# Attention pairs in a decoder layer: both heads' probabilities transposed together, two pairs back, and the weighted values moved to the keys' bank

## What was changed

Both heads' probabilities are transposed in one row of eight transposes right behind the scores, and for pair s-2 in place of s-1; the exponentials therefore write two alternating buffers (`prob[j % 2]`, `rsum[j % 2]`). The weighted values of pair s-2 go to the second bank of psW, behind the keys of pair s+1 once these are copied, and the output projection in a step is that of pair s-3; psT holds transposed probabilities alone. Their split into high and low parts stands at the head of the next step on both engines, ahead of the minima on VectorE. Around it the order shifts: the quarters of the upper value half are projected in steps 2 to 5, the normalized rows are transposed ahead of the output projection, into one bank of psT and one of psW, the two halves k of a query/key product are taken in the order 1, 0, the residual is added in step 2, the first group's lower value half is projected in steps 0 and 1 and no longer ahead of them, and the end of the attention is reordered for the longer pipeline. In the experts' stage the weight offset of a tile is read behind the transposes of the tile two ahead, no longer in front of them.

```diff
+        Z_MIXED = ((1, psT[:, 0, :]), (0, psW[:, 0, :]))
+        Z_FIRST = ((1, psW[:, 0, :]), (0, psT[:, 0, :]))
+        Z_IN_T = ((1, psT[:, 0, :]), (0, psT[:, 1, :]))
+        Z_IN_W = ((1, psW[:, 0, :]), (0, psW[:, 1, :]))
+
+        def z_transposes(pe, g, halves):
             pe.wait_ge(z_done, (g + 1) * TPG)
-            for k in range(KT):
+            for k, bank in halves:
                 for t in range(TPG):
-                    mm = nc.tensor.transpose(banks[:, k, t * P:(t + 1) * P], z[:, t, k * P:(k + 1) * P], ident[:])
+                    mm = nc.tensor.transpose(bank[:, t * P:(t + 1) * P], z[:, t, k * P:(k + 1) * P], ident[:])
                 mm.then_inc(zT_mm, 1)
...
-            prob = ab("prob", [P, TPG * 2, P])
+            prob = [ab(f"prob{n}", [P, TPG * 2, P]) for n in range(2)]
             psums = ab("psums", [P, TPG * 2])
-            rsum = ab("rsum", [P, TPG * 2])
+            rsum = [ab(f"rsum{n}", [P, TPG * 2]) for n in range(2)]
             pT = ab("pT", [P, 2, GT])
-            oT = [ab(f"oT_{n}", [P, 2, TPG, P], F32R) for n in ("hi", "lo")]
+            oT = [ab(f"oT_{n}", [P, TPG, P], F32R) for n in ("hi", "lo")]
...
+            V_AT = 2
+            ZT_AT = PAIRS - 2
...
                 def pT_copy(s):
-                    act.wait_ge(pT_mm, 2 * s - 1)
+                    act.wait_ge(pT_mm, 2 * s + 1)
                     nc.scalar.activation(pT[:, 0, :], psT[:, 0, :], ACT.Copy).then_inc(pT0_copied, 1)
 
-                def oT_split(s, parity):
-                    act.wait_ge(oT_mm, s)
-                    nc.scalar.activation(flat(oT[0][:, parity, :, :]), psT[:, 1, :], ACT.Copy).then_inc(oT_hi, 1)
-
-                def step(G, j, after, depth=2):
+                def oT_split(s):
+                    act.wait_ge(oT_mm, s + 1)
+                    nc.scalar.activation(flat(oT[0][:]), psW[:, 1, :], ACT.Copy).then_inc(oT_hi, 1)
+
+                def step(G, j, after, depth=3):
 
                     s = G * PAIRS + j
+                    if depth > 2:
+                        oT_split(s - 3)
                     if depth > 1:
-                        oT_split(s - 1, j % 2)
-                    if depth > 0:
-                        pT_copy(s)
+                        pT_copy(s - 2)
...
                     for i in range(2):
                         act.wait_ge(min_done, 2 * s + i + 1)
-                        if depth > 0:
-                            act.wait_ge(pT_mm, 2 * s + i - 1)
+                        if i == 0 and depth > 1:
+                            act.wait_ge(pT_mm, 2 * (s - 1))
                         for n in range(i * TPG, (i + 1) * TPG):
-                            e = nc.scalar.activation(prob[:, n, :], flat(psS[:])[:, n * P:(n + 1) * P], ACT.Exp,
+                            e = nc.scalar.activation(prob[j % 2][:, n, :], flat(psS[:])[:, n * P:(n + 1) * P], ACT.Exp,
                                                      bias=nmin[:, n:n + 1], scale=-1.0, accum_out=psums[:, n:n + 1])
                         e.then_inc(exp_done, 1)
...
                 first_hi(Q)
-                z_split_hi(act, 0, psW)
+                z_split_hi(act, 0, Z_FIRST)
                 first_hi(K)
+                q_copy(0, 0)
                 first_hi(V)
-                q_copy(0, 0)
-                for t in range(TPG):
-                    v_copy(0, 0, t, t % 2)
-                    if t == 0:
-                        first_hi(3)
+                first_hi(3)
...
-                def step(G, j, after, causal=True, depth=2, sub=0):
+                def oT_split(s):
+                    dve.wait_ge(oT_hi, s + 1)
+                    nc.vector.tensor_tensor(flat(oT[1][:]), psW[:, 1, :], flat(oT[0][:]).bitcast(F32),
+                                            ALU.subtract).then_inc(oT_lo, 1)
+
+                def step(G, j, after, causal=True, depth=3, sub=0):
 
 
                     s = G * PAIRS + j
                     row_g = G + 1 - after * NGRP
+                    if depth > 2:
+                        oT_split(s - 3)
                     for i in range(2):
-                        if i and depth > 1:
-                            oT_split(s - 1, j % 2)
                         dve.wait_ge(s_mm, 2 * s + i + 1)
...
+                    if depth > 1:
+                        pT_copy(s - 2)
...
-                        if i == 0 and depth > 0:
-                            pT_copy(s)
...
-                        for k in range(KT):
+                        if n == K and evacuated is not None:
+                            pe.wait_ge(oT_lo, evacuated)
+                        for i, k in enumerate((1, 0)):
                             if n == Q and jj == 0:
-                                pe.wait_ge(z_lo, g * KT + k + 1)
+                                pe.wait_ge(z_lo, g * KT + (KT if evacuated is not None else i + 1))
                             c = slice(jj * P, (jj + 1) * P)
                             mm = product(psW[:, n, :], (wh[n][:, k, c], wl[n][:, k, c]), (hi[:, k, :], lo[:, k, :]),
-                                         k == 0, k == KT - 1)
+                                         i == 0, i == KT - 1)
                         mm.then_inc(qk_mm, 1)
...
-                def v_first_half(sub, G):
+                def v_first_half(sub, G, s, tiles=range(TPG)):
 
                     wait_lo(pe, f"{'wx'[sub]}v lower")
-                    for t in range(TPG):
-                        if t < 2:
-
-                            pe.wait_ge((q_copied, k_copied)[t], G * PAIRS + 1)
+                    for n, t in enumerate(tiles):
+                        if n < 2:
+
+                            pe.wait_ge((k_copied, q_copied)[n], s + 2)
                         else:
                             pe.wait_ge(v_copied, G * 2 * TPG + t - 1)
-                        v_project(sub, 0, t, t % 2)
+                        v_project(sub, 0, t, (t + 1) % 2)
...
-                def p_transposes(s, i, first=False):
-
-                    pe.wait_ge(prob_done, 2 * s + i - 1)
-                    if not first and i == 1:
-                        pe.wait_ge(oT_lo, s - 1)
-                    for n in range(TPG):
-                        mm = nc.tensor.transpose(psT[:, i, n * P:(n + 1) * P], prob[:, i * TPG + n, :], ident[:])
-                    mm.then_inc(pT_mm, 1)
+                def p_transposes(s, j):
+
+                    for i in range(2):
+                        for n in range(TPG):
+                            mm = nc.tensor.transpose(psT[:, i, n * P:(n + 1) * P], prob[j % 2][:, i * TPG + n, :], ident[:])
+                        mm.then_inc(pT_mm, 1)
 
                 def weighted_values(s, j):
 
-                    pe.wait_ge(pT0_copied, s)
-                    pe.wait_ge(pT1_copied, s)
+                    pe.wait_ge(pT0_copied, s + 1)
+                    pe.wait_ge(pT1_copied, s + 1)
                     for b in range(TPG):
                         keys = slice(b * P, (b + 1) * P)
                         for h, r in enumerate(head_rows):
                             c = slice(j * P + h * HD, j * P + (h + 1) * HD)
-                            mm = nc.tensor.matmul(psT[r, 1, keys], v[:, b, c], pT[:, h, keys], start=True, stop=True,
-                                                  skip_group_check=True)
+                            mm = nc.tensor.matmul(psW[r, 1, keys], v[:, b, c], pT[:, h, keys],
+                                                  start=True, stop=True, skip_group_check=True)
                     mm.then_inc(oT_mm, 1)
 
-                def out_project(j, parity):
+                def out_project(j):
 
                     for t in range(TPG):
-                        mm = product(psA[:, t // 2, (t % 2) * D:(t % 2 + 1) * D], tuple(o[:, parity, t, :] for o in oT),
+                        mm = product(psA[:, t // 2, (t % 2) * D:(t % 2 + 1) * D], tuple(o[:, t, :] for o in oT),
                                      (wo_hi[:, j, :], wo_lo[:, j, :]), j == 0 and t % 2 == 0, j == PAIRS - 1,
                                      skip_group_check=True)
                     mm.then_inc(proj_mm, 1)
 
-                def step(sub, G, j, after, depth=2):
+                def step(sub, G, j, after, depth=3):
 
 
 
                     s = G * PAIRS + j
 
+                    if depth > 1:
+                        pe.wait_ge(prob_done, 2 * (s - 1))
+                        if j == PAIRS - 1:
+                            pe.wait_ge(z_lo, (L0 if after == 2 else G + 1) * KT + 1)
                     scores(s, first=depth == 0)
-                    if depth > 0:
-                        p_transposes(s, 0)
-                    if j + 1 < PAIRS:
-                        if after == 2 and j == PAIRS - 2:
-                            pe.wait_ge(z_lo, (L0 + 1) * KT)
-                        qk_project(sub, G, j + 1)
-                    elif after < 2:
-                        qk_project(after, G, j + 1)
+                    if depth > 1:
```

(175 more changed lines are left out.)

57 lines of the change are left out of this document (20 added, 37 removed).

## What the kernel has to compute

```python
q = (x @ Wq).reshape(b, s, HEADS, HEAD_DIM)
k = (x @ Wk).reshape(b, s, HEADS, HEAD_DIM)
v = (x @ Wv).reshape(b, s, HEADS, HEAD_DIM)
scores = SCALE * jnp.einsum('bqhd,bkhd->bhqk', q, k)
causal = jnp.triu(jnp.ones((s, s), dtype=x.dtype), k=1)
scores = scores + MASK_PENALTY * causal
attn = jax.nn.softmax(scores, axis=-1)
out = jnp.einsum('bhqk,bkhd->bqhd', attn, v).reshape(b, s, HEADS * HEAD_DIM)
return out @ Wr
...
x = x + _L0_attn_ref(_layernorm(x, axis=-1), L0_attn_Wq, L0_attn_Wk, L0_attn_Wv, L0_attn_Wr)
x = x + _L0_xattn_ref(_layernorm(x, axis=-1), ctx_1024, ctx_1024, L0_xattn_w_q, ...)
x = x + _L0_ffn_ref(_layernorm(x, axis=-1), ...)
```

## The kernel as it stood

| | |
|---|---|
| median of 3 runs | 806.74 us (804.8 to 809.34) |
| profiled execution, its time | 803.02 us |
| its span | 801.2 us, 16940 instructions |
| TensorE matmul (PE) busy | 775.8 us, 97% |
| TensorE weight load (PEld) busy | 660.6 us, 82% |
| VectorE, ScalarE, GpSimd busy | 418.7, 453.1, 282.4 us |
| granted TensorE clock, mean | 0.995 of full speed |
| transposes of probabilities (L789), 512 | 80.3 us busy, mean 279 ns of one |
| copy of the keys (L607), 64 | 43.9 us busy, mean 686 ns of one |
| copy of transposed probabilities, ScalarE and VectorE | 599 ns, 681 ns of one |

### Profiler output for the unedited kernel

One profiled execution on the slowest core, in us unless ns is written; L12 is line 12 of the kernel. 1 busy time (PEld: TensorE's weight loads), 2 busy tenths in 40 slices (PEclk: granted clock), 3 DMA queues, 4 the chain that ended last, 5 costly groups with the idle time before them and its releaser, 6 DMA issues. The chain is left out here.

```text
span 801.2 us, 16940 instructions
## 1 busy us (share of the span) xinstructions
PE 775.8 (97%) x5859; PEld 660.6 (82%) x5859; DVE 418.7 (52%) x1265; ACT 453.1 (57%) x1475; POOL 282.4 (35%) x302
## 2 busy tenths in 40 slices
PE   8899999999999999999999999999989998999993
PEld 6788888888888888888888888888767887999883
DVE  4656464465546655443444454446757744333176
ACT  4766565666656767665566556656735443555221
POOL 1544225223422555452244225224300771000375
PEclk9999999999999999999999999999999999999998
DMA  6798000000000102000000000200022455776245
GB/s 220 269 391 265 1 1 0 0 0 0 0 0 1 54 27 80 2 1 27 1 0 26 0 0 0 105 1 27 1 112 99 169 191 180 214 209 196 74 132 144
DMA packets 33607, 64.53 MB, mean 81 GB/s; under 512 B 3412, under 2 KB 15060, under 8 KB 32980
## 3 DMA queue, kind: packets, MB, share of 16 engines
q1 hardware_dynamic: 29172, 51.01, 19.0%
q0 software_dynamic: 4096, 12.59, 4.7%
q10 hardware_dynamic: 288, 0.26, 0.1%
HBM read 38.02 MB, written 30.02 MB: 85 GB/s over the span
## 5 line engine op out<-in xcount | busy, mean ns | idle before, releaser
L438 POOL TENSOR_TENSOR prob<-prob,rsum 128x512 f32<-128x512 f32 x128 | 133.1, 1040 | 350.5 <-DVE rsum L653 350.5
L534 ACT ACTIVATE prob<-psS,nmin 128x128 f32<-128x128 f32 x512 | 180.7, 367 | 50.7 <-PE psT L789 41.3
L632 DVE CUSTOM_DVE_ANT_0 psS<-psS,mask 128x128 f32<-128x128 f32 x256 | 66.4, 322 | 79.9 <-PE psS L778 79.9
L534 ACT ACTIVATION_READ_ACCUMULATOR prob<-psS,nmin 128x1 f32 x512 | 105.3, 206 | 0.0
L635 DVE TENSOR_REDUCE nmin<-psS 128x4 f32<-128x512 f32 x64 | 43.9, 686 | 82.2 <-PE psS L778 82.0
L789 PE MATMUL psT<-ident,prob 128*128 128x128 f32 x512 | 80.3, 279 | 1.7 <-DVE oT_lo L615 1.7
L142 PE MATMUL psA<-wo_lo,oT_hi 128*128 128x256 f32 x256 | 77.1, 301 | 0.0
L512 ACT ACTIVATE v<-psW 128x512 f32<-128x512 f32 x64 | 38.2, 597 | 67.7 <-PE psW L144 67.7
L778 PE MATMUL psS<-kt,q 64*128 64x128 f32 x1024 | 74.4, 285 | 1.9 <-ACT prob L534 1.9
L789 PEld LDWEIGHTS psT<-ident,prob 128*128 128x128 f32 x512 | 58.5, 140 | 18.7 <-issue 2.3
L516 ACT ACTIVATE pT<-psT 128x512 f32<-128x512 f32 x64 | 38.4, 599 | 61.8 <-PE psT L789 61.7
(11 more groups left out here) (284 smaller groups left out, 1932.2 us busy)
## 6 DMA issues: line engine op xcount, KB each, us to landing
hs<-above SPq DMA_DIRECT2D x1, 9984.0 KB, 30.0
stage<-hs SPq DMA_DIRECT2D x39, 256.0 KB, 2.8
ys<-z SPq DMA_DIRECT2D x39, 128.0 KB, 1.9
w_lo<-w_raw SPq DMA_DIRECT2D x4, 1024.0 KB, 7.8
stage<-ctxT SPq DMA_DIRECT2D x4, 512.0 KB, 4.1
out<-xres SPq DMA_DIRECT2D x16, 128.0 KB
xres<-x SPq DMA_DIRECT2D x3, 512.0 KB, 7.7
stage<-wq SPq DMA_DIRECT2D x2, 512.0 KB, 5.2
```

Source lines behind the costliest of these rows:

```text
L438: nc.gpsimd.tensor_tensor(prob[:, r, :], prob[:, r, :], rsum[:, r].unsqueeze(2).broadcast_to([P, TPG, P]), ALU.mult).then_inc(prob_done, 1)
L534: e = nc.scalar.activation(prob[:, n, :], flat(psS[:])[:, n * P:(n + 1) * P], ACT.Exp, bias=nmin[:, n:n + 1], scale=-1.0, accum_out=psums[ ...
L632: m = nc.vector.tensor_tensor_reduce(sc, sc, mask[:], 1.0, LARGE, ALU.add, ALU.min, nmin[:, i * TPG + n:i * TPG + n + 1])
```

## A guess before measuring

TensorE was taken to bound the rewritten stage. Minus 2.5, plus 0.7, plus 1.8, plus 1.5 gave about plus 1.5 us, yet 806.5 us, no change, was forecast for a possibly larger gain; range 800.5 to 813.

## Measured

The edit cost 0.72% of the run time.

The changed kernel took 812.68 us, the kernel before 806.79 us in the runs beside it: ratio 1.0072, 95% interval 1.0054 to 1.0089, so 4.4 to 7.2 us slower. The profiled execution of the changed kernel took 811.33 us, span 809.5 us, 8.3 us longer than the span before; this pair lies further apart than the medians (5.9 us). One execution of the changed kernel took 862.3 us, at a mean granted clock of 0.848, and is left out of the ratio; in its eleven others the mean granted clock was 0.993.

The account below looks back on a forecast made before the run.

Parts of the forecast that it names:

- TensorE bounds the 64 steps and only its waits and switches count: Attention's 64 steps: TensorE busy 419.20 of 420.00 us, so other engines' work counts only where TensorE comes to wait.
- Merging the transposes gains 0.6 to 4.5 us: 64 steps: the second head's four transposes cost 0.44 us alone, 0.37 to 0.43 behind the first four; 0.01 to 0.07 gained a step.
- 0.7 us for the changed place of the row transposes: Normalized rows' transposes, now between next pair's projection and output projection: about 0.1 us more in each of seven groups.
- The start: about 4 us of waits in place of 2.2: Attention's start: first scores wait for the keys' copy, each pair of value projections 1 to 2 us; plus 1.8 us.
- The end: about 1.5 us: End of the attention: one step more has to drain, about 1.5 us more waiting.
- The later offset read stays hidden: Experts' stage: reading the weight offset behind the transposes should stay hidden, with nothing entered in the sum.
- the strongest way to a slower kernel: Experts' stage: each of 39 offset reads shows 0.2 us behind only four queued transposes, giving 814 us; slower overall 0.27.
- The sum itself: Whole kernel: minus 2.5, plus 0.7, plus 1.8, plus 1.5, about plus 1.5 us; taken as 806.5 us, no change.
- the hope behind the sum: Whole kernel: the gain term may be larger where waits of the sequencer fall away; no size given.

## Review

### Why the prediction was wrong

The kernel is 0.72% slower (0.54 to 0.89%); I had forecast no change, at 806.5 us, with 0.27 for slower. The time of 812.68 us lies just within the range that ended at 813, but the direction was missed.

**The main cause** is that the merged transposes gained nothing in the 64 steps (eight in a row take 0.85 us, four and four had taken 0.41 and 0.44), while the pipeline, now one pair longer, has to be filled and emptied with waits, of which the start has the most. The value projections of the first group were moved into the first two steps, into the bank in which the next pair's keys are computed, so that TensorE waited for VectorE's copy of the keys, and that copy stands behind a pair's minima and exponentials: 1.45 and 2.24 us, with 0.88 us before the first scores 4.57 us of waits, against 1.86 + 0.36 = 2.22 before. An experiment shows this part in the times. With only the target of these projections changed to two idle banks (and the offset read back in its old place) the waits were 1.43 us and the kernel took 807.20 us beside 807.54 for the kernel before, ratio 0.9995 (0.9977 to 1.0013), while with the offset read put back alone it was 1.0075 (1.0047 to 1.0102).

That the idle banks take back the whole loss doesn't mean that the start was the whole loss. At equal work the changed kernel lost 2.2 us in the start, 1.5 us in the 55 steps behind it and 1.2 us at the end in the profiled pair; the late offset read, moved alone into the kernel before, cost 1.3 us in the times (-0.2 to 2.7). That is 6.2 us, beside 5.9 us between the medians. The idle banks shortened the start by 3.8 us, 1.0 us further than the kernel before, and the twelve executions with them had a higher granted clock, 0.9938 in the mean against 0.9921 in the 23 of the kernel before beside them, by my estimate 1.4 us (0.0017 of 808). The clock does not explain the slower kernel: its mean was 0.9931 in eleven executions of the changed kernel, and 0.9920 and 0.9921 in 29 and 23 executions of the kernel before beside later runs.

Going back to the old order of the projections took back little (1.0050, 1.0033 to 1.0067, waits 4.55 us): transposing two pairs back leaves a third step to be filled before the first transposes.

Step by step:

- *TensorE bounds the 64 steps and only its waits and switches count.* Right: busy 419.02 of 420 us after the change, 419.20 before.
- *Merging the transposes gains 0.6 to 4.5 us, entered in the sum as 2.5.* This step failed first. Eight in a row take 0.85 us up to the next matmul; the two groups of four had taken 0.41 and 0.44 us, the slow first output matmul included. The saving is 0.00 to 0.01 us a step. I had taken the distance of two durations, 1.03 and 0.66 or 0.60 us, and put the middle of the outcomes in the sum, although the start times in the same rows gave the price directly. From the ninth pair to the last, the stretch even grew from 484.32 to 484.99 us. The Trainium skill, "TensorE: Matmul & The Clock Gate", Part 4, states about 275 ns for a 128x128 bf16 transpose in one kernel's context; the trace agrees for the f32 ones here, median 273 ns. That is how long one lasts, not what one more costs, which is 0.11 us here.
- *0.7 us for the changed place of the row transposes, 0.1 us a group for a change of kind.* The mechanism failed. The 55 steps lost 1.5 us at equal work, and not by a change of kind: the ordinary step with these transposes is 8.23 us in both kernels. In two steps the row transposes, now ahead of the output projection, waited 0.59 and 0.19 us for ScalarE's copy of the queries, and these steps were 0.96 and 0.39 us longer than before. Two other groups of self-attention grew by 0.09 and 0.10 us (70.98 to 71.08), and steps without row transposes are up to 0.04 us longer (7.34 to 7.38). That the stretch grew by 0.67 us between its ends, as if the term had been met, is luck: it no longer holds 0.88 us of work.
- *The start: about 4 us of waits in place of 2.2.* Right in mechanism and near in size in the profiles: 4.57 us, and 2.2 us lost. What it left out is the clock: in one profile of a kernel with the same waits the granted clock was 0.64 of full from 32 to 36 us, behind a 2.23 us wait, and cost 1.3 us more.
- *The end: about 1.5 us.* Near: 1.2 us at equal work. The largest wait there, 1.71 us, was for VectorE's copy out of the transposes' bank, behind 1.8 us of statistics; with these moved behind the copy the wait was gone and the tail 1.37 us shorter.
- *The later offset read stays hidden.* Wrong in the trace: it shows as 0.4 to 0.6 us from the transposes to the next matmul in about two of three tiles, in place of 0.35 to 0.39. Moved alone into the kernel before it gave a ratio of 1.0016 (0.9998 to 1.0033), which holds 1, and 79.23 us for the stage where that kernel's profile had 76.10. It was named as the strongest way to a slower kernel, at 0.2 us a read and 7.5 us; in the profiles it is 0.08 us a read and 3.1 us, in the times 1.3 us (0.16% of 806.55), with an interval from -0.2 to 2.7. How much of the 5.9 us it is stays open: with the read put back alone the changed kernel was no faster (1.0075), and with the early read the stage took 76.1 to 79.4 us.
- *The sum itself.* This step failed too. The terms added up to 1.5 us more than 806.74, so 808.2 us, and I took 806.5 on the hope that further waits of the sequencer would fall away, with no row behind it. With the merging at 0, and 1.3 us for the reads, the same terms give 806.7 + 0.7 + 1.8 + 1.5 + 1.3 = 812.0 us, so the 2.5 us of the merging and the hope behind the sum are what turned a slower kernel into no change; the interval of the ratio times 806.79 us is 811.1 to 814.0.

### What to carry to other kernels

Where an engine is 99% busy in the steady state, lengthening the pipeline gained nothing by itself here and was paid at both ends: count the steps before the first consumer and after the last producer, and look for what fills them. When work is spread over those steps, ask which bank it writes and who has to empty that bank first; an idle bank was worth more here than the old order of the work (ratio 0.9995 against 1.0050). Before comparing a stretch of two timelines, check that both kernels have done the same work at its ends: a set of transposes moved past the last scores made a loss of 1.5 us look like 0.7 here. And read the price of one more instruction from the distance of starts in the timeline, never from durations of overlapping ones or from a group's busy time.

### What the runs showed of the hardware

- Transposes of 128x128 f32 cost 0.11 us each in a row (0.85 us for eight, up to the next matmul, 0.41 for four), although behind a long matmul four of them take only 0.36 us. So the saved change of kind (0.08 us on the first fp32r matmul behind them, 0.20 us to the next start in place of 0.12) was used up.
- In the start the granted clock fell to about 0.58 from 12 to 16 us in three profiles, in which TensorE had waited 1.86, 1.94 and 2.39 us before its first projection, and stayed 1.00 in the five others, in which it had waited 1.07 to 1.60 us. A wait of 2.2 us before the second pair of value projections was followed by such a fall in one profile of three.
- The experts' stage with the early read took 76.1 to 79.4 us from one profiled execution to another. Where it took 79.4 us, TensorE paused about 0.2 us in front of each turn from the middle of the loop on; what sets that in is open.
